# A mixture-of-experts router: its four rounds written out without the fifth, the shared down product in three blocks, and the last batch routed ahead of its second shared half

## The chip, the cores and the metric

One core of a Trainium2 chip runs the whole program. The metric is the device time of one execution in microseconds (us). Engines are named as in the profile: PE (TensorE, with its weight loads as PEld), DVE (VectorE), ACT (ScalarE), POOL (GpSimd) and SP (the queue that issues most DMAs). Each runs its own instructions in order and they wait for one another through counting semaphores.

## The reference, cut to what matters

Four blocks act on x of 4 batches x 256 tokens x 256 features, each with a residual and a layer norm in front: attention over a context, a quantised feed-forward layer, a plain attention over the context, and a mixture of experts. Only the last is touched:

```
logits  = x @ gate_w.T                      # 64 experts
scores  = softmax(logits); top 6 per token
slot    = position of the token within its expert (tokens in order), kept if < 32
buf[e, slot] = x[token]                     # 64 experts x 32 slots
y       = (silu(buf @ w_gate) * (buf @ w_up)) @ w_down
out     = sum over the 6 of weight * y      # back to the tokens
shared  = (silu(x @ sw_gate) * (x @ sw_up)) @ sw_down     # 352 inner features
result  = x + out + shared
```

A token's slot depends on the tokens ahead of it in all earlier batches, so batches are routed one after another, and an expert can start only when the last batch is routed.

## The kernel before, in words

Tokens lie on the 128 partitions, two tiles (t = 0, 1) to a batch. The stages for the first three blocks come first and end at about 292 us. Then comes the **routing loop**, one round for each batch b, and then the **expert loop**, 16 groups of 4 experts.

One round of the routing loop, in PE's order (lines 848 to 890), each step with the semaphore that it waits for:

- the shared gate and up products of tile 0 into banks 4 and 5 and of tile 1 into bank 7 and bank b (L855, 16 matmul rows in the trace); ahead of tile 1 it waits until the slots of the batch before are added up (`d_kept`);
- `turn(b+1)`: the normalised tokens of the next batch transposed (L627), and, once ACT has copied them to `xT` (L997), `logits(b+1)` (L842). In the fourth round this is done for a fifth batch that does not exist: x has two spare tiles of zeros for it;
- the positions within the experts (L867 to L870), which wait for DVE's selection (`d_sel`), ACT's Silu of both tiles (`d_ssg`) and POOL's running count (`d_acc`);
- the gated shared tiles transposed in four blocks of 88 features (L875, waits for DVE's product `d_sh`), copied by ACT to `shT` (L1148), and the shared down product, four blocks for each tile (L881), which stays in bank b, where the experts add to it later;
- `slot info`: 32 small products with a one-hot matrix (L888), which wait for DVE's one-hot matrix (`d_D`) and POOL's weights (`d_rt`).

DVE's order in a round: normalise the next batch (L1198), select the top 6 of both tiles (L1518 to L1522), gate both shared tiles (L1526), turn positions into the one-hot matrix (L1529, L1531, L1533), softmax of the next batch (L1497 to L1505), add the slot info to `kept` (L1539, which sets `d_kept`). ACT's: Silu of two tiles (L1143), copy `xT`, copy two `shT`, Exp of the next batch (L1135).

After the loop one product puts `kept` into expert order (L910, `d_order`); DVE copies it (L1543), makes token numbers (`toki`, L1545), then slot masks, two fills and the slot weights (L1546 to L1552, the last sets `info`). POOL waits for `toki` and gathers the tokens of each group by indirect DMA (L510). PE waits for `info` and for the first gather, transposes it (L906) and runs the groups: gate and up (L922), adding earlier groups to the tokens' banks (L896), transposes (L933, L934), down (L940, L944, which sets `e_dn`).

Expert weights lie in six slots. The first six groups are loaded long before the routing. SP loads a later group g (L378 to L384) when group g - 6 has set `e_dn`. The shared weights are loaded by SP between the stages (L369 to L372). The order within each engine is written out by hand; there is no planner.

Of the kernel before, what the change touches and what calls it, by code (L numbers as in the profile page):

```python
# [13 lines left out]
ALU = mybir.AluOpType  # L14
# [8 lines left out]
P = 128  # L23
# [4 lines left out]
TB = S // P  # L28
# [16 lines left out]
IA, IB = 112, 64  # L45
JS = IS // CE
GE = P // CAP
# [53 lines left out]
def mega_kernel(nc, x_d, ctx_d, seg_d, msk_d, wkvc_d, wdq_d, wuq_d, wqr_d, wuk_d, wkr_d, wuv_d, wo_d,  # L101
# [7 lines left out]
    with ExitStack() as ctx:  # L109
# [13 lines left out]
        def bank(k, n=1):  # L123
            return PS[:, 512 * k:512 * (k + n)]
# [159 lines left out]
        sgu = take(KD * 2 * IS).rearrange("p (a k i) -> p a k i", k=KD, a=2)  # L284
        sdn = take(JS * D, CE).rearrange("p (j n) -> p j n", j=JS)
        gw = take(D, E)
# [30 lines left out]
        DT = take(RING * T // 2).bitcast(BF16).rearrange("p (r t) -> p r t", r=RING)  # L317
        shT = take(TB * JS * P, CE).rearrange("p (t j q) -> p t j q", t=TB, j=JS)
        assert top[0] <= bc_top
# [10 lines left out]
        def _(sp):  # L330
# [40 lines left out]
            sp.dma_start(sgu[:, 1].rearrange("p k i -> p (k i)"), su_d.rearrange("(p k) i -> p (k i)", p=P)).then_inc(on("late_in"), 16)  # L371
            sp.dma_start(sdn[:, :, :], sd_d.rearrange("(j p) n -> p j n", p=CE)).then_inc(on("late_in"), 16)  # L372
            sp.dma_start(m8, msk_d.partition_broadcast(P)).then_inc(on("msk_in"), 16)
# [25 lines left out]
            if stop < "C":  # L399
                sp.wait_ge(on("late_in"), 80)  # L400
                sp.wait_ge(on("msk_in"), 16)
# [114 lines left out]
        def _(pe):  # L516
# [221 lines left out]
            if stop >= "B":  # L738
# [77 lines left out]
                if stop >= "C":  # L816
                    pe.wait_ge(on("late_in"), 80)
# [19 lines left out]
            if stop >= "D":  # L837
# [7 lines left out]

                turn("d", 0, 6, xnb)
                logits(0)
                with pe.Fori(0, B) as b:

                    for t, outs in enumerate(((bank(4), bank(5)), (bank(7), PS[:, ds(b * 512, 512)]))):  # L850
                        if t:
                            pe.wait_ge(on("d_kept"), b + 1)
                        for a in range(2):
                            for k in range(KD):
                                ins = mm(outs[a][:, 0:IS], xT[:, k, t * P:(t + 1) * P], sgu[:, a, k, :],  # L855
                                         start=(k == 0), stop=(k == KD - 1))
                        ins.then_inc(on("d_sgp"), 1)

                    pe.wait_ge(on("d_sub"), b + 1)
                    turn("d", b + 1, 6, xnb)  # L860
                    logits(b + 1)

                    pe.wait_ge(on("d_sel"), b * TB + TB)
                    pe.wait_ge(on("d_ssg"), b * TB + TB)
# [7 lines left out]
                    for t in range(TB):  # L872
                        pe.wait_ge(on("d_sh"), b * TB + (t + 1))
                        for j in range(JS):
                            ins = pe.transpose(bank(4 + t)[0:CE, j * P:(j + 1) * P], sh[:, t, j * CE:(j + 1) * CE], ident)  # L875
                        ins.then_inc(on("d_shTp"), 1)

                    for t in range(TB):
                        pe.wait_ge(on("d_shT"), b * TB + (t + 1))
                        for j in range(JS):  # L880
                            ins = mm(PS[:, ds(b * 512 + t * D, D)], shT[:, t, j, :], sdn[:, j, :],  # L881
                                     start=(j == 0 and t == 0), stop=False, skip_group_check=True)
                        ins.then_inc(on("d_shd"), 1)
# [6 lines left out]
                    ins.then_inc(on("d_info"), 1)  # L890

                def add_slots(u, first, last, done=None):
# [9 lines left out]
                def turn_slots(g, r):  # L902
# [4 lines left out]
                    ins.then_inc(on("e_xTp"), 1)  # L907

                pe.wait_ge(on("d_kept"), B + 1)
                mm(bank(7)[:, 0:NG * RC], regroupb[:, :], kept[:, :, :].rearrange("p g r -> p (g r)"),  # L910
                   start=True, stop=True).then_inc(on("d_order"), 1)

# [42 lines left out]
        def _(act):  # L955
# [176 lines left out]
            if stop >= "D":  # L1132
# [5 lines left out]
                route_exp(0)  # L1138
                with act.Fori(0, B) as b:
                    for t, gate in enumerate((bank(4), bank(7))):  # L1140
# [3 lines left out]
                    turned("d", b + 1, 6)  # L1144
# [22 lines left out]
        def _(v):  # L1167
# [318 lines left out]
            if stop >= "D":  # L1486
# [6 lines left out]
                def scores(b):  # L1493
# [12 lines left out]
                    v.wait_ge(on("d_w"), b + 1)  # L1506

                scores(0)
                with v.Fori(0, B) as b:
                    ch.enter(b, 4 + TB * 3)  # L1510
                    v.wait_ge(on("d_xTp"), b + 1)
                    v.wait_ge(on("xn_out"), b * 16 + 16)
                    normalise(b + 1, 3, "d_xn", pairs=True)
                    v.wait_ge(on("d_acc"), b + 1)
                    for t in range(TB):
# [6 lines left out]
                        ts(selb[:, t, :], rest[:, t, 0:E], -2.0, None, ALU.is_equal).then_inc(on("d_sel"), 1)  # L1522
                    for t in range(TB):
                        v.wait_ge(on("d_ssg"), b * TB + (t + 1))
                        up = PS[:, ds(b * 512, 512)] if t else bank(5)
                        tt(sh[:, t], sh[:, t], up[:, 0:IS], ALU.mult).then_inc(on("d_sh"), 1)  # L1526

# [7 lines left out]
                       slotb[:, :, :].unsqueeze(1).broadcast_to([P, TB * NG, CAP, GE]), ALU.is_equal).then_inc(on("d_D"), 1)  # L1535
                    scores(b + 1)
# [4 lines left out]
                ch.leave(B)  # L1541
# [67 lines left out]
```

## Time and profile before

| | us |
|---|---|
| median of 3 runs | 466.0 (464.84 to 467.87) |
| the profiled execution | 466.15, its span 464.4 |
| routing loop on PE | from about 295.5 to 349.75, four rounds |
| expert loop on PE | from 354.86 to 455.2 |

| engine | busy us | share of the span |
|---|---|---|
| PE | 365.4 | 79% |
| PEld | 256.9 | 55% |
| DVE | 295.1 | 64% |
| ACT | 149.2 | 32% |
| POOL | 170.6 | 37% |

The chain of waits that ended last is 52% PE, 23% DVE, 9% "issue" and 3% DMA. "issue" in the chain is time for which the profile names no releaser. An average over the span hides that the stages have different limits: in this kernel the first stages wait much on DVE, while routing and experts run on PE. PE's granted clock has two levels here, 1.00 of full (2.4 GHz) and 0.50 (1.2 GHz); the means between them in the rows are mixtures in time.

### The profile page before, as it was taken

How to read it: one execution, taken by the hardware profiler on the slowest of the kernel's cores; microseconds unless marked ns; L12 is line 12 of the kernel's file. 1: busy time of each engine (PE TensorE's matmuls, PEld its weight loads, DVE VectorE, ACT ScalarE, POOL GpSimd, SP SyncE). 2: the span in 40 equal slices, each digit the busy share in tenths (PEclk: the TensorE clock that was granted, in tenths of full speed). 3: DMA queues.
4: the chain of work that ended last, by engine and by line, in shares of the span. 5: the costliest groups of instructions: out<-in, count | busy, mean ns of one | idle time of the engine just before them, and what ended most of it. 6: DMA issues, size and time to landing. Idle time of an engine off the chain costs nothing.

```text
span 464.4 us, 7155 instructions
## 1 busy us (share of the span) xinstructions
PE 365.4 (79%) x2511; PEld 256.9 (55%) x2511; DVE 295.1 (64%) x668; ACT 149.2 (32%) x281; POOL 170.6 (37%) x277
## 2 busy tenths in 40 slices
PE   4499970888799796874426777999995999999776
PEld 2476640666686684733223556677772656566445
DVE  2961729688877868579999976755664344444243
ACT  2274330210301206525445361244432222223121
POOL 2057299999999994000000001211124111110000
PEclk9999996899989899786576555599997999999899
DMA  7994100110000000049993006000002699999952
GB/s 187 273 246 115 33 2 0 15 60 0 0 0 1 0 1 1 1 125 298 251 292 68 1 12 196 25 0 23 23 0 59 201 317 297 270 276 257 253 138 90
DMA packets 43402, 51.17 MB, mean 110 GB/s; under 512 B 6257, under 2 KB 40977, under 8 KB 43153
## 3 DMA queue, kind: packets, MB, share of 16 engines
q1 hardware_dynamic: 41761, 47.17, 39.5%
q0 software_dynamic: 1616, 3.68, 3.0%
q8 instruction: 15, 0.25, 0.2%
q14 instruction: 10, 0.08, 0.1%
HBM read 48.73 MB, written 2.10 MB: 109 GB/s over the span
## 4 chain that ended last, share of the span: by engine, by line
PE 52%; DVE 23%; issue 9%; POOL 6%; SPq 4%; ACT 3%; DMA 3%; DVEq 1%; POOLq 0%
PE PS L896 10%; PE PS L922 5%; PE PS L657 5%; PE PS L855 5%; PE PS L881 3%; PE PS L695 2%; PE PS L701 2%; SPq L345 2%; PE PS L644 2%; DVE arena L1321 2%; PE PS L940 2%; PE PS L944 2%; DMA arena<-in_L_xattn_W_qr 2%; POOL raw L437 2%; POOL arena L437 2%
## 5 line engine op out<-in xcount | busy, mean ns | idle before, releaser
L896 PE MATMUL PS<-arena 128*128 128x256 bf16 x432 | 52.7, 273 | 0.0
L481 POOL TENSOR_TENSOR rstd<-ve,cst 128x2 f32 x12 | 8.7, 734 | 110.9 <-DVE ve L1189 110.9
L896 PEld LDWEIGHTS PS<-arena 128*128 128x128 bf16 x432 | 42.4, 98 | 5.0 <-issue 0.4
L510 POOL DMA_INDIRECT arena<-xn_scratch,toki x17 | 16.4, 963 | 62.0 <-PE PS L906 53.8
L1273 DVE TENSOR_TENSOR arena<-PS,cst 128x512 f32<-128x512 f32 x32 | 21.8, 689 | 22.2 <-PE PS L644 20.1
L657 PE MATMUL PS<-arena 128*128 (+1 forms) x128 | 33.2, 418 | 0.0
L1565 DVE TENSOR_SCALAR arena<-PS,wslot 128x256 f32<-128x256 f32 x16 | 7.7, 484 | 39.9 <-PE PS L944 39.9
L644 PE MATMUL PS<-arena 96*128 96x256 f32 x128 | 29.7, 384 | 1.4 <-ACT arena L1002 1.4
L657 PEld LDWEIGHTS PS<-arena 128*128 128x128 f32 x128 | 27.2, 217 | 4.3
L962 ACT COPY arena<-PS 128x512 f32<-128x512 f32 (+3 forms) x34 | 18.8, 553 | 28.3 <-PE PS L616 12.9
L644 PEld LDWEIGHTS PS<-arena 96*128 96x128 f32 x128 | 23.8, 190 | 6.8 <-ACT arena L1002 2.7
L997 ACT COPY xT<-PS 128x512 f32<-128x512 f32 x9 | 5.3, 585 | 56.0 <-PE PS L627 56.0
L922 PE MATMUL PS<-arena 128*32 128x352 f32 x192 | 19.1, 519 | 5.3 <-issue 4.8
L855 PE MATMUL PS<-arena,xT 128*128 128x352 f32 x64 | 22.4, 509 | 0.0
L701 PEld LDWEIGHTS PS<-arena 128*128 128x128 f32 x128 | 17.2, 195 | 6.2 <-issue 5.7
L1161 ACT CAST arena<-arena 128x256 bf16<-128x256 f32 x16 | 6.5, 405 | 42.0 <-DVE arena L1565 42.0
L695 PE MATMUL PS<-arena 96*128 (+1 forms) x32 | 17.5, 628 | 2.2 <-DVE arena L1277 1.2
L751 PE MATMUL PS<-slot,raw 128*128 128x512 bf16 (+3 forms) x64 | 16.2, 429 | 3.4 <-DVE x L1337 2.7
L651 PE MATMUL PS<-cst,arena 128*128 128x128 f32 x64 | 10.7, 321 | 10.3 <-DVE arena L1323 10.3
L627 PE MATMUL PS<-cst,xnb 128*128 128x128 f32 x36 | 6.6, 314 | 15.4 <-DVE xnb L1198 14.7
L1277 DVE TENSOR_TENSOR arena<-arena 128x256 f32<-128x256 f32 x32 | 17.8, 567 | 0.0
L792 PE MATMUL PS<-identb,arena 128*88 128x128 bf16 x64 | 7.3, 282 | 13.0 <-DVE arena L1440 13.0
(273 smaller groups left out, 869.3 us busy)
## 6 DMA issues: line engine op xcount, KB each, us to landing
arena<-in_L_ffn_w_gate SPq DMA_DIRECT2D x12, 704.0 KB, 10.9
arena<-in_L_ffn_w_up SPq DMA_DIRECT2D x12, 704.0 KB, 12.6
arena<-in_L_ffn_w_down SPq DMA_DIRECT2D x12, 448.0 KB, 11.6
arena<-in_L_ffn_w_down SPq DMA_DIRECT2D x24, 128.0 KB, 10.2
slot<-in_L_ffn_w_gate SPq DMA_DIRECT2D x4, 704.0 KB, 11.3
slot<-in_L_ffn_w_up SPq DMA_DIRECT2D x4, 704.0 KB, 12.6
arena<-in_L_xattn_W_o SPq DMA_DIRECT2D x1, 2048.0 KB, 18.1
slot<-in_L_ffn_w_down SPq DMA_DIRECT2D x4, 448.0 KB, 12.1
```

The source lines that it names most:

```text
L437: po.indirect_dma_start(mats[m][3][0:C1, j * D:(j + 1) * D], None, w, bass.IndirectOffsetOnAxis(ap=didx[:, j:j + 1], axis=0)).then_inc(on( ...
L510: po.indirect_dma_start(xs[:, g % RING, :], None, xn_d, bass.IndirectOffsetOnAxis(ap=toki[:, g % NG:g % NG + 1], axis=0)).then_inc(on(f"xs ...
L644: ins = mm(bank(r % 4)[:, i * S:(i + 1) * S], wqr[:, r, i, :], qcT, start=True, stop=True)
L657: ins = mm(bank(5 + 2 * t)[:, 0:D], PT[:, t, r, :], G[:, ds(b, 1), r, :].squeeze(1), start=(r == 0), stop=(r == 7))
L695: mm(o, qcT[:, t * P:(t + 1) * P], U[:, ds(b, 1), h8 * 512:(h8 + 1) * 512].squeeze(1), start=True, stop=False, skip_group_check=True)
L701: ins = mm(o[:, i * P:(i + 1) * P], qcs[:, 4 * h8 + i, t * P:(t + 1) * P], KR[:, ds(b, 1), :].squeeze(1), start=False, stop=(i == 3), skip ...
L855: ins = mm(outs[a][:, 0:IS], xT[:, k, t * P:(t + 1) * P], sgu[:, a, k, :], start=(k == 0), stop=(k == KD - 1))
L896: ins = mm(PS[:, n * D:(n + 1) * D], DT[:, u, n * P:(n + 1) * P], ysp[:, u, q, :], start=False, stop=False, skip_group_check=True)
L922: ins = mm(bank(5)[j * CAP:(j + 1) * CAP, 0:2 * IE].rearrange("p (a i) -> p a i", a=2), bT[:, u, k, j * CAP:(j + 1) * CAP], ring_gu[slot][ ...
L962: cp(out, in_).then_inc(on("w_ev"), 1)
L1273: tt(qtmp[:, r % 2], bank(r % 4).rearrange("p (a t) -> p a t", a=2), cossin, ALU.mult).then_inc(on("a_rope"), 1)
L1277: tt(qcs[:, r - 1, :], qtmp[:, (r - 1) % 2, 0], qtmp[:, (r - 1) % 2, 1], ALU.add).then_inc(on("a_rot"), 1)
```

## The change

The loops over the batches on PE, ACT and DVE are replaced by Python loops, so each round stands as its own instructions; the fifth batch's transpose, logits, softmax and normalisation are gone. The shared down product takes its 352 features in blocks of 128, 128 and 96 instead of four of 88, which also changes how the weight `sdn` is loaded (two DMAs instead of one) and how much ACT copies (384 columns instead of 512). In the first three rounds the next batch's logits stand behind positions and the shared transposes. In the last round the order is another: tile 0's shared products, positions, tile 1's shared products, slot info, and then the rest of the shared work around the product that orders the slots; DVE gates tile 1 behind `toki`. Logits and shared gates of the last batch use other banks. SP's and POOL's code is otherwise the same.

```
+SC = ((0, 128), (128, 256), (256, IS))
...
-            sp.dma_start(sdn[:, :, :], sd_d.rearrange("(j p) n -> p j n", p=CE)).then_inc(on("late_in"), 16)
+            sp.dma_start(sdn[:, 0:2, :], sd_d[0:256, :].rearrange("(j p) n -> p j n", p=P)).then_inc(on("late_in"), 16)
+            sp.dma_start(sdn[0:IS - 256, 2:3, :].squeeze(1), sd_d[256:IS, :]).then_inc(on("late_in"), 16)
...
+                def shared_turn(b, t):
+                    pe.wait_ge(on("d_sh"), b * TB + (t + 1))
+                    for j, (lo, hi) in enumerate(SC):
+                        ins = pe.transpose(bank(4 + t)[0:hi - lo, j * P:(j + 1) * P], sh[:, t, lo:hi], ident)
+                    ins.then_inc(on("d_shTp"), 1)
+
+                def shared_out(b, t):
+                    pe.wait_ge(on("d_shT"), b * TB + (t + 1))
+                    for j, (lo, hi) in enumerate(SC):
+                        ins = mm(bank(b)[:, t * D:(t + 1) * D], shT[0:hi - lo, t, j, :], sdn[0:hi - lo, j, :],
+                                 start=(j == 0 and t == 0), stop=False, skip_group_check=True)
+                    ins.then_inc(on("d_shd"), 1)
...
+                for b in range(B - 1):
+                    for t in range(TB):
+                        shared_in(b, t)
+                    pe.wait_ge(on("d_sub"), b + 1)
+                    turn("d", b + 1, 6, xnb)
+                    pe.wait_ge(on("d_ssg"), b * TB + TB)
+                    positions(b)
+                    for t in range(TB):
+                        shared_turn(b, t)
+                    logits(b + 1)
+                    for t in range(TB):
+                        shared_out(b, t)
+                    slot_info(b)
+
+                last = B - 1
+                shared_in(last, 0)
+                pe.wait_ge(on("d_kept"), B)
+                positions(last)
+                pe.wait_ge(on("d_sub"), B)
+                pe.wait_ge(on("d_sh"), last * TB + 1)
+                shared_in(last, 1)
+                slot_info(last)
+                shared_turn(last, 0)
+                pe.wait_ge(on("d_kept"), B + 1)
+                mm(bank(7)[:, 0:NG * RC], regroupb[:, :], kept[:, :, :].rearrange("p g r -> p (g r)"),
+                   start=True, stop=True).then_inc(on("d_order"), 1)
+                shared_out(last, 0)
+                shared_turn(last, 1)
+                shared_out(last, 1)
...
-                        cp(shT[:, t].rearrange("p j q -> p (j q)"), bank(4 + t)[0:CE, :]).then_inc(on("d_shT"), 1)
-                    route_exp(b + 1)
+                        cp(shT[:, t].rearrange("p j q -> p (j q)"), bank(4 + t)[:, 0:3 * P]).then_inc(on("d_shT"), 1)
+                    if b < B - 1:
+                        route_exp(b + 1)
...
                 v.tensor_copy(toki[:, :], tok[:, :]).then_inc(on("toki"), 1)
+                gated(B - 1, 1)
                 link(stt(tokm[:, :], tok[:, :], -1.0, info[:, :, 2:3].squeeze(2), ALU.add, ALU.add))
```

`shared_in(b, t)`, `positions(b)` and `slot_info(b)` hold the same products as the loop did; `gated(b, t)` is L1526 behind its wait for Silu. In the last round DVE does `gated(3, 0)` only, between the selection and the one-hot matrix.

## Rows read from the trace of the kernel before

**Rows 1.** Stretches: start:end and length, each engine's busy us (x), clock, DMA share, GB/s.

```profile
233.00:239.00 6.00, 2.96 (x31) 2.10 (x29) 5.93 (x9) 3.48 (x4) 0.00 (x0) 1.00 1.09 284
311.10:349.75 38.65, 35.91 (x268) 27.59 (x267) 23.26 (x81) 15.00 (x23) 7.25 (x24) 1.00 0.04 14
354.86:363.02 8.16, 7.70 (x66) 4.09 (x70) 1.13 (x3) 2.72 (x5) 3.51 (x4) 0.76 0.29 82
363.02:431.71 68.69, 68.69 (x721) 40.87 (x720) 29.36 (x72) 19.91 (x60) 10.39 (x11) 1.00 1.06 279
431.71:449.55 17.84, 12.99 (x120) 7.55 (x121) 5.78 (x14) 4.14 (x11) 0.00 (x0) 0.90 0.93 225
```

**Rows 2.** Chain of waits, second round of routing: start us, us, what.

```profile
303.11 0.45 PE PS L627 x4
...
311.10 4.86 PE PS L855 x16
315.96 0.45 PE PS L627 x4
...
316.44 0.59 ACT xT L997
...
317.07 1.10 PE PS L842 x8
...
318.32 0.47 PE PS L875 x4
...
318.81 0.59 ACT arena L1148
...
319.45 3.72 PE PS L881 x16
323.17 0.79 PE PS L888 x32
```

**Rows 3.** Chain of waits, from the last round's end into the first expert group.

```profile
349.85 0.43 DVE raw L1539
...
351.79 2.94 DMA arena<-xn_scratch,toki
...
354.86 0.68 PE PS L906 x2
...
355.98 2.57 PE PS L922 x16
```

**Rows 4.** Chain of waits, late expert groups.

```profile
448.16 1.39 issue
449.55 1.39 PE PS L922 x16
```

**Rows 5.** Timeline of SP: start us, us, engine, line, operation, the first late load.

```profile
363.08 0.39 SPq L378 DMA_DIRECT2D arena<-in_L_ffn_w_gate  x1
```

**Rows 6.** Chain of waits in an early stage, and weight loads grouped: busy us, mean ns.

```profile
166.81 3.46 PE PS L657 x16
...
L881 PEld LDWEIGHTS PS<-arena 88*128 88x128 f32 x45 | 8.4, 190 | 2.0 <-ACT arena L1148 1.0
```

**Rows 7.** Timeline of ACT and DVE in the second round, and the slot weights.

```profile
313.63 0.46 ACT L1143 ACTIVATE raw<-PS 128x352 f32<-128x352 f32 x1 [3.06 <-PE PS L855]
...
314.90 0.20 DVE L1522 TENSOR_SCALAR selb<-raw 128x64 bf16<-128x64 f32 x1
...
316.00 0.46 ACT L1143 ACTIVATE raw<-PS 128x352 f32<-128x352 f32 x1 [1.90 <-PE PS L855]
...
316.61 0.52 DVE L1526 TENSOR_TENSOR raw<-raw,PS 128x352 f32<-128x352 f32 x1 [1.07 <-ACT raw L1143]
...
318.36 0.29 DVE L1529 SCALAR_TENSOR_TENSOR rres<-selb,PS 128x128 f32<-128x128 bf16 x1 [1.23 <-PE PS L870]
...
318.94 2.30 DVE L1533 TENSOR_TENSOR mag<-posb,slotb 128x4096 bf16<-128x4096 bf16 x1
...
353.89 0.29 DVE L1552 TENSOR_REDUCE wslot<-wsel 128x16 f32<-128x192 f32 x1
```

More of the change, by code:

```diff
@@ L45 @@
 IA, IB = 112, 64
-JS = IS // CE
+SC = ((0, 128), (128, 256), (256, IS))
 GE = P // CAP
@@ L284, in mega_kernel @@
         sgu = take(KD * 2 * IS).rearrange("p (a k i) -> p a k i", k=KD, a=2)
-        sdn = take(JS * D, CE).rearrange("p (j n) -> p j n", j=JS)
+        sdn = take(3 * D).rearrange("p (j n) -> p j n", j=3)
         gw = take(D, E)
@@ L317, in mega_kernel @@
         DT = take(RING * T // 2).bitcast(BF16).rearrange("p (r t) -> p r t", r=RING)
-        shT = take(TB * JS * P, CE).rearrange("p (t j q) -> p t j q", t=TB, j=JS)
+        shT = take(TB * 3 * P).rearrange("p (t j q) -> p t j q", t=TB, j=3)
         assert top[0] <= bc_top
@@ L399, in _ @@
             if stop < "C":
-                sp.wait_ge(on("late_in"), 80)
+                sp.wait_ge(on("late_in"), 96)
                 sp.wait_ge(on("msk_in"), 16)
@@ L816, in _ @@
                 if stop >= "C":
-                    pe.wait_ge(on("late_in"), 80)
+                    pe.wait_ge(on("late_in"), 96)
                     pe.wait_ge(on("b_us"), 1 + B * TB)
@@ L844, in logits, with shared_in, positions @@
                     ins.then_inc(on("d_lp"), 1)
[L846 to L861, printed above, removed]
+                def shared_in(b, t):
+                    if t:
+                        pe.wait_ge(on("d_kept"), b + 1)
+                    gate = bank(4) if t == 0 else bank(7) if b < B - 1 else bank(6)
+                    for a, o in enumerate((gate, bank(b) if t and b < B - 1 else bank(5))):
+                        for k in range(KD):
+                            ins = mm(o[:, 0:IS], xT[:, k, t * P:(t + 1) * P], sgu[:, a, k, :],
+                                     start=(k == 0), stop=(k == KD - 1))
+                    ins.then_inc(on("d_sgp"), 1)
+                def positions(b):
                     pe.wait_ge(on("d_sel"), b * TB + TB)
-                    pe.wait_ge(on("d_ssg"), b * TB + TB)
                     pe.wait_ge(on("d_acc"), b + 1)
@@ L871, in _, with slot_info @@
                     ins.then_inc(on("d_posp"), 1)
[L872 to L883, printed above, removed]
+                def shared_turn(b, t):
[9 more added lines that the diff above has]
+                    ins.then_inc(on("d_shd"), 1)
+                def slot_info(b):
                     pe.wait_ge(on("d_D"), b + 1)
@@ L890, in _ @@
                     ins.then_inc(on("d_info"), 1)
+                turn("d", 0, 6, xnb)
+                logits(0)
+                for b in range(B - 1):
[26 more added lines that the diff above has]
+                shared_out(last, 1)
                 def add_slots(u, first, last, done=None):
@@ L907, in turn_slots @@
                     ins.then_inc(on("e_xTp"), 1)
-                pe.wait_ge(on("d_kept"), B + 1)
-                mm(bank(7)[:, 0:NG * RC], regroupb[:, :], kept[:, :, :].rearrange("p g r -> p (g r)"),
-                   start=True, stop=True).then_inc(on("d_order"), 1)
                 pe.wait_ge(on("info"), 1)
@@ L1138, in _ @@
                 route_exp(0)
-                with act.Fori(0, B) as b:
-                    for t, gate in enumerate((bank(4), bank(7))):
+                for b in range(B):
+                    for t in range(TB):
+                        gate = bank(4) if t == 0 else bank(7) if b < B - 1 else bank(6)
                         act.wait_ge(on("d_sgp"), b * TB + (t + 1))
@@ L1143, in _ @@
                         fn(sh[:, t], gate[:, 0:IS], ACT.Silu).then_inc(on("d_ssg"), 1)
-                    turned("d", b + 1, 6)
+                    if b < B - 1:
+                        turned("d", b + 1, 6)
                     for t in range(TB):
@@ L1147, in _ @@
                         act.wait_ge(on("d_shd"), b * TB + 1)
-                        cp(shT[:, t].rearrange("p j q -> p (j q)"), bank(4 + t)[0:CE, :]).then_inc(on("d_shT"), 1)
-                    route_exp(b + 1)
+                        cp(shT[:, t].rearrange("p j q -> p (j q)"), bank(4 + t)[:, 0:3 * P]).then_inc(on("d_shT"), 1)
+                    if b < B - 1:
+                        route_exp(b + 1)
                 act.wait_ge(on("e_xTp"), 1)
@@ L1506, in scores, with gated @@
                     v.wait_ge(on("d_w"), b + 1)
+                def gated(b, t):
+                    v.wait_ge(on("d_ssg"), b * TB + (t + 1))
+                    up = bank(b) if t and b < B - 1 else bank(5)
+                    tt(sh[:, t], sh[:, t], up[:, 0:IS], ALU.mult).then_inc(on("d_sh"), 1)
                 scores(0)
[L1509 to L1513, printed above, removed]
+                for b in range(B):
+                    if b < B - 1:
+                        v.wait_ge(on("d_xTp"), b + 1)
+                        v.wait_ge(on("xn_out"), b * 16 + 16)
+                        normalise(b + 1, 3, "d_xn", pairs=True)
                     v.wait_ge(on("d_acc"), b + 1)
@@ L1522, in _ @@
                         ts(selb[:, t, :], rest[:, t, 0:E], -2.0, None, ALU.is_equal).then_inc(on("d_sel"), 1)
[L1523 to L1526, printed above, removed]
+                    gated(b, 0)
+                    if b < B - 1:
+                        gated(b, 1)
                     v.wait_ge(on("d_posp"), b + 2)
@@ L1535, in _ @@
                        slotb[:, :, :].unsqueeze(1).broadcast_to([P, TB * NG, CAP, GE]), ALU.is_equal).then_inc(on("d_D"), 1)
-                    scores(b + 1)
+                    if b < B - 1:
+                        scores(b + 1)
                     v.wait_ge(on("d_info"), b + 1)
@@ L1540, in _ @@
                     v.wait_ge(on("d_kept"), b + 2)
-                ch.leave(B)
                 v.wait_ge(on("d_order"), 1)
```

## The prediction, made before the changed kernel was run

> **What bounds the kernel now.** I read the stretches first [rows 1]. In the three full-clock rounds of routing (311.10 to 349.75) PE is busy 35.91 of 38.65 us at clock 1.00, DVE only 23.26 and ACT 15.00: the stage is PE's, with small pauses. In the expert stretch up to 431.71 PE is busy without a gap, but DMA is full as well (share 1.06). In the next stretch PE is busy only 12.99 of 17.84 us while DMA runs on at 0.93: the weights of the last groups come late, and the chain shows such a pause as 1.39 us of "issue" ahead of the last group's gate product [rows 4]. So the end is set by the weight stream. That stream starts at 363.08, at once behind group 0's down product [rows 5], and from there never lacks work. Hence the reading on which everything rests: **whatever brings group 0's end forward brings the end forward by as much**, and nothing that only speeds PE inside the expert loop does.
>
> The chain of one round [rows 2] shows what PE is doing: shared products 4.86, transposes 0.45, then PE waits while ACT copies `xT` (0.59, with 0.02 and 0.04 of handing over), logits 1.10, positions 0.15 (to 318.32), four transposes 0.47, a second wait for ACT (0.59), the shared down product 3.72, slot info 0.79: 12.86 in all. Behind the last round [rows 3] PE does almost nothing from the `kept` sum at 349.85 until the first gather has landed at 354.73: 5.01 us from that sum to the first transpose at 354.86.
>
> **Rounds one to three.** I lay the new order on the second round's rows, counted from its start [rows 2, 7].
> - Shared products and `turn` as before: 5.31. Positions now wait for the second Silu (316.00 + 0.46, so 5.36): 5.40 to 5.55.
> - Three transposes instead of four for each tile, 0.47 / 4 each: 0.35. Tile 0 ends at 5.90. Tile 1 waits for DVE's gate, which ends at 317.13, 6.03 in; with 0.05 of handing over it runs to 6.43. What queues behind this wait, logits, would have had to wait anyway until 5.93 for ACT's copy, which is now covered by positions and transposes.
> - Logits 1.10: 7.53. Both copies to `shT` fit beside them; at the old 0.59 the second ends near 7.05.
> - Shared down product: 12 rows instead of 16, at 3.72 / 16 = 0.2325 each, 2.79: 10.32.
> - Slot info 0.79: **11.11**. Its one-hot matrix takes 2.88 us (318.36 to 321.24) behind the gate, so it is ready at about 8.95, the slack being 1.4.
>
> A round saves 1.75: 0.93 is the product, the rest the two waits, less what PE then waits for Silu and gate. Three rounds: **5.25**.
>
> No row shows this product with 128 rows contracted. The nearest [rows 6] is L657, 16 matmuls of the same kind with 128 rows in 3.46, 0.216 each; at that pace the four rounds gain another 0.8. I take 0.2325, the row of the product itself. The weight loads last 0.19 each [rows 6]; 16 of them, 3.04 us, lie within the same 3.72, so they hide beside the running matmuls.
>
> The Trainium skill, TensorE: Matmul & The Clock Gate, Part 3, says that a weight load overlaps running matmuls only where the two use different row groups. By it the loads would not hide and a round would lose; rows 6 disagree for 128 rows and rows 2 for 88, so I give it only the small chance below.
>
> **The last round**, from its start. Tile 0's shared products take half of 4.86: 2.43. Its Silu starts 2.53 in (313.63) and ends at 2.99; DVE starts 0.15 behind a Silu (316.46 to 316.61) and gates in 0.52: 3.66. The selection must be done too: it now ends 4.00 into the round (315.10) with a normalisation ahead that this round does not have, so I put it below 3.1 and keep 0.4 as the bound. Positions lie beside this, and the one-hot matrix follows the gate: 3.69 + 2.88 = 6.57. PE waits at the gate (its bank is needed), 1.1 us idle, then does tile 1's products, 3.71 to 6.14, and waits for the matrix: slot info 6.62 to 7.41. Everything after the `kept` sum is the same chain: 7.51 + 5.01 = **12.52** to the first expert transpose, against 12.86 + 0.10 + 5.01 = 17.97 now. Gain **5.45**.
>
> What stands in that wait now: shared transposes of tile 0 before the ordering product, done before `kept` (7.76 against 7.94); then tile 0's down product (1.40, to about 9.7); gate of tile 1 behind `toki`, about 9.75; transposes, copy, product: 10.1, 10.75, 12.15. That is 0.4 ahead of 12.52; if it slips, it costs what it slips, at most some 0.5. DVE's 0.52 also pushes the slot weights: they end 2.39 behind the gather's start (354.18 against 351.79), then 2.91, and the gather lands at 2.94. A tie, bound 0 to 0.2. Dropped work on DVE and ACT lay beside PE and is costed at nothing. SP issues one DMA more (an issue took 0.39 [rows 5]) long before the weights behind it are read; nothing waits.
>
> **Group 0.** PE came to it after a pause with the clock down (mean 0.76 [rows 1]): gate and up took 2.57 [rows 3] against 1.39 at full clock [rows 4], the transposes 0.68, of which half would go. Without the long pause I expect full clock: 1.18 + 0.34 = **1.5**, bounds 0 and 1.5. For it: with PE busy 2.96 of 6.00 us in short pieces the clock stayed at 1.00 (233 to 239 [rows 1]), and the new last round has no pause over 1.1.
>
> **Sum**: 5.25 + 5.45 + 1.5 = 12.2. From the profiled execution's 466.15 (0.15 above the median of 466.0) that is 453.95: **454**.
>
> **Rivals.**
> - *The clock falls in the last round.* It has pauses of 1.1, 0.5, 0.5 and 0.4 us. For: it did fall ahead of group 0. Against: the 233 to 239 row. If it falls only at the end, group 0's 1.5 is lost: 455.5. If it falls in the first pause, tile 1's products cost 2.4 more, the shared down products, which then set the start of group 0, 2.8 more, and the last batch gains nothing: 460.9.
> - *The weight stream is not tied to group 0* and lands when it lands: the gain becomes more waiting in the last groups, 466. For: share 1.06 for 69 us. Against: its first issue is 0.06 behind group 0.
> - *Weight loads don't hide at full height* (that page's rule as a mechanism): 12 x (0.19 + 0.2325) = 5.07 instead of 2.79, so three rounds lose 0.5 each instead of gaining 1.75, and the last batch's two products reach 14.4 instead of 12.52: about 463. Against: rows 6.
> - *Slower: instruction supply.* The three rounds that repeated a loop now come as fresh code on PE, DVE and ACT. If fetching stops an engine on the chain twice in each, for as long as a small gather takes to land (2.94 [rows 3]), six stops cost 17.6: 471.6; from 4.2 stops on it is slower than before. Against: the first pass through the loop, itself fresh, took 7.99 from the end of its shared products to its end (303.11 to 311.10), the second 8.00 (315.96 to 323.96) [rows 2].
>
> **How the numbers follow.** Forecast 0.76, clock 0.11, stream 0.05, loads 0.03, supply 0.05. Range: below, the faster product (0.8) and the runs' spread (464.84 against 466.0): 451.5. Above, selection 0.4, slips of 0.7, group 0's 1.5 and the spread, which reaches well into the clock case: 459. A difference under 1% (4.7 us) of this kernel can't be told from no change. Faster by more: forecast and clock, 0.87; within: stream and loads, 0.08; slower: supply, 0.05.
>
> **What would show it.** Each step has its mark in the profile after: a round of 11.1 with no pause on PE for `xT` or `shT`; 12 rows of the shared down product in 2.8; the first gather about 9.4 into the last round and the first expert transpose at 12.5; gate and up of group 0 at 1.4; the pauses in the last groups as long as now. It is wrong if the first late weight load moves by 12 and the end by less, if PE pauses between rounds, or if the clock is at 0.50 in the last round.

## The result, and the profile after

The changed kernel took 452.75 us (median of 4 runs, 450.12 to 454.73), the kernel before beside it on the same chip 466.94 (464.84 to 469.95): a ratio of 0.9663, 95% interval 0.9606 to 0.9721. On the 466.0 of the prediction that is 450.3, so the gain is 15.7 us by the ratio, 14.2 by these medians, where 12.2 were forecast; 450.3 lies below the range's lower end of 451.5. The same kernel timed again in five rounds gave 455.11 against 467.15, ratio 0.9717 [0.9679, 0.9756], a gain of 13.2; on 466.0 that is 452.8, inside the range, and the first interval (447.6 to 453.0) reaches into it too. Ratios leave out runs more than 1.5% above the fastest of the same kernel, while medians and extremes hold all runs. The profiled execution took 454.73, its span is 452.6.

Stretches of the kernel after, core 0 (columns as in [rows 1]): rounds two and three, the last round up to the first expert transpose, group 0, the groups that run without a gap, and the groups that wait.

```profile
308.17:329.72 21.55, 21.31 (x168) 16.28 (x168) 15.30 (x54) 10.53 (x17) 5.37 (x16) 1.00 0.08 25
329.72:342.04 12.32, 10.40 (x72) 6.61 (x73) 9.01 (x29) 1.95 (x5) 4.72 (x11) 1.00 0.04 13
342.04:348.65 6.61, 6.14 (x66) 3.72 (x70) 1.13 (x3) 1.43 (x4) 3.82 (x4) 1.00 0.35 102
348.65:411.67 63.02, 63.02 (x660) 37.42 (x660) 26.96 (x66) 18.26 (x55) 10.39 (x11) 1.00 1.06 271
411.67:437.76 26.09, 18.82 (x180) 11.19 (x181) 8.17 (x20) 6.02 (x16) 0.00 (x0) 0.93 0.99 233
```

In a full round PE is now busy 21.31 of 21.55 us: the pauses of [rows 1] are gone. The clock is 1.00 in the last round and in group 0, where it was 0.76. The last two rows are the same picture as before: the late weights run at 1.06 of the DMA engines' share, and PE waits for them in the end (18.82 busy of 26.09).

The chain of waits of the kernel after, from the second round into group 0 (start us, us, what). L853 is the shared gate and up products, L862 positions, L871 the shared transposes, L843 logits, L877 the shared down product, L886 slot info, L1170 Silu, L1176 the copy to `shT`, L1540 the gate, L1566 the one-hot matrix, L936 the expert transpose, L948 gate and up.

```profile
308.17 4.85 PE PS L853 x16
313.04 0.47 ACT raw L1170
...
313.88 0.78 PE PS L871 x6
314.66 0.84 PE PS L843 x8
315.50 2.65 PE PS L877 x12
318.16 0.79 PE PS L886 x32
318.94 4.85 PE PS L853 x16
...
329.72 2.48 PE PS L853 x8
332.22 0.47 ACT raw L1170
332.72 0.52 DVE raw L1540
...
333.73 2.30 DVE mag L1566
...
336.08 0.96 PE PS L886 x32
...
338.00 1.56 PE PS L877 x6
...
340.46 1.56 PE PS L877 x6
342.04 0.42 PE PS L936 x2
...
342.92 1.39 PE PS L948 x16
```

A round is 10.77 (308.17 to 318.94) against 12.86, with one wait left, for the second Silu. In the last round the first wait of the chain is DVE's gate and one-hot matrix, as forecast; at its end PE's own second shared product closes at 342.02, and the expert transpose follows at once.

SP's timeline of the kernel after (start us, us, engine, line, operation), its first late weight load:

```profile
348.71 0.39 SPq L379 DMA_DIRECT2D arena<-in_L_ffn_w_gate  x1
```

It starts 14.37 earlier than in [rows 5], again 0.06 behind group 0's end. But 101.3 us lay between this load and the end of the span before (464.4 - 363.08), and 103.9 lie there now, so the profiled span fell by only 11.8. Where the extra time shows, in the chain of the late groups:

```profile
411.67 1.12 issue
...
418.52 3.51 issue
422.03 2.58 PE PS L948 x16
...
429.39 1.34 issue
...
436.46 1.30 issue
437.76 1.39 PE PS L948 x16
```

Four waits for late weights, 7.27 us in all, where the kernel before had three, 4.85 in all: the 1.39 of [rows 4] and these two.

```profile
431.71 2.33 issue
...
441.30 1.13 issue
```

Behind the wait of 3.51 gate and up ran at half clock (2.58 against 1.39, as in [rows 3]). The length of the wait alone does not decide this: behind 2.33 in the kernel before they took 2.57, behind 3.06 in the second profile of the changed kernel (`a2_again`) 1.39.

### The profile page after: what moved, and what is told of

Same layout as the page of the kernel before. It is cut to its first block, busy times and chain, and to the rows that moved or that the text cites. A ratio compares the mean times of both kernels' runs of the same rounds, so it can differ in the third digit from the quotient of the medians.

```text
span 452.6 us, 6929 instructions
## 1 busy us (share of the span) xinstructions
PE 357.3 (79%) x2472; PEld 251.5 (56%) x2475; DVE 293.2 (65%) x661; ACT 145.4 (32%) x277; POOL 171.5 (38%) x277
## 4 chain that ended last, share of the span: by engine, by line
PE 49%; DVE 25%; issue 10%; POOL 6%; SPq 4%; ACT 3%; DMA 2%; DVEq 1%; POOLq 0%
PE PS L926 10%; PE PS L948 5%; PE PS L658 4%; PE PS L853 4%; PE PS L696 3%; PE PS L702 3%; PE PS L877 2%; SPq L345 2%; DVE arena L1350 2%; DMA arena<-in_L_xattn_W_qr 2%; PE PS L966 2%; PE PS L970 2%; POOL arena L438 2%; POOL raw L438 2%; PE PS L645 2%
## 5 line engine op out<-in xcount | busy, mean ns | idle before, releaser
L658 PE MATMUL PS<-arena 128*128 (+1 forms) x128 | 33.3, 420 | 0.0
L948 PE MATMUL PS<-arena 128*32 128x352 f32 x192 | 17.9, 492 | 7.7 <-issue 7.3
L853 PE MATMUL PS<-arena,xT 128*128 128x352 f32 x64 | 22.0, 498 | 0.9 <-issue 0.9
L702 PE MATMUL PS<-arena 128*128 (+1 forms) x128 | 17.7, 283 | 0.0
```

The lines of the kernel that those rows point to most:

```text
L658: ins = mm(bank(5 + 2 * t)[:, 0:D], PT[:, t, r, :], G[:, ds(b, 1), r, :].squeeze(1), start=(r == 0), stop=(r == 7))
L702: ins = mm(o[:, i * P:(i + 1) * P], qcs[:, 4 * h8 + i, t * P:(t + 1) * P], KR[:, ds(b, 1), :].squeeze(1), start=False, stop=(i == 3), skip ...
L853: ins = mm(o[:, 0:IS], xT[:, k, t * P:(t + 1) * P], sgu[:, a, k, :], start=(k == 0), stop=(k == KD - 1))
L948: ins = mm(bank(5)[j * CAP:(j + 1) * CAP, 0:2 * IE].rearrange("p (a i) -> p a i", a=2), bT[:, u, k, j * CAP:(j + 1) * CAP], ring_gu[slot][ ...
```

## Experiments

The theory: PE sets the routing, each piece saved there starts the late weight stream earlier, and the stream's length then sets the end. Rivals: the stream ends when it ends whatever its start; the written-out code costs fetches; the size of a round's gain comes from something other than the product and the waits. Each ratio is to the kernel before, timed beside it. The intervals of `u2` and `u3` overlap that of the changed kernel, so what these two say of it rests on their traces, not on their times.

**The blocks alone** (`e1_blocks`: the kernel before with three blocks of 128, 128 and 96):

```
-for j in range(JS): transpose(... sh[:, t, j * CE:(j + 1) * CE])     # 4 x 88
+for j, (lo, hi) in enumerate(SC): transpose(... sh[:, t, lo:hi])     # 128, 128, 96
```

> The kernel before with one part of the change alone: the shared down product in blocks of 128, 128 and 96, loop and order as they were. Theory (the parts add up, each worth what it takes off PE's path in a round): 12 instead of 16 products at about 0.22 us with the first one's start kept (2.85 instead of 3.72), one transpose less ahead of ACT's copy (0.12), a narrower copy (0.10): 1.1 us a round, so a round of 11.8 instead of 12.86 and group 0's end 4.4 us earlier than the kernel before (363.08 in its profile, so about 358.7), and the time 4 us shorter. Rival (weight loads do not hide at full height): a round of about 13.4, the time 2 us longer.

Measured: 464.38 against 469.63, ratio 0.9945 [0.9890, 1.0001], which does not quite exclude no change; the trace tells more. A round fell from 12.86 to 11.80, by 1.06, so half of a round's gain is the blocks'. Its chain shows the two waits for ACT still in place, and what stands behind each:

```profile
313.50 0.59 ACT xT L998
...
314.14 1.10 PE PS L843 x8
...
315.79 0.49 ACT arena L1149
...
316.32 2.86 PE PS L882 x12
```

The product of 12 rows takes 2.86 here and 2.65 in the changed kernel, the logits 1.10 here and 0.84 there. It is the same work on the same tiles at clock 1.00; here each begins on a PE that has just waited for a copy.

**The loops written out alone** (`e2_written_out`: all else as before, the fifth batch included):

```
-with pe.Fori(0, B) as b:        # likewise on ACT and DVE
+for b in range(B):
```

> The kernel before with its three loops written out as four plain rounds, order, blocks and the fifth batch kept. Theory: nothing on PE's path changes, rounds of 12.86, group 0's end within 0.5 us of 363.08, time the same. Rival 1 (instruction supply): pauses of some us on PE, DVE or ACT at the starts of rounds, time longer by 1 or more. Rival 2 (the loop's turn cost something on the path): rounds shorter by 0.1 to 0.4, so 0.4 to 1.6 us gained in all.

Measured: 467.96, ratio 0.9978 [0.9931, 1.0025]. Stretches (columns as above): two rounds, and group 0.

```profile
307.21:332.87 25.66, 23.84 (x179) 18.36 (x180) 15.41 (x54) 10.86 (x16) 5.61 (x16) 1.00 0.07 22
350.90:360.10 9.20, 8.74 (x66) 4.62 (x70) 1.13 (x3) 2.72 (x5) 3.46 (x4) 0.67 0.25 73
```

A round is 12.83, as before, with no pause that the kernel before lacks: fetching fresh code costs nothing that shows, and the loop's own turn cost nothing either. The Trainium skill, Runtime: NRT & Kernel Launch, section Instruction fetch mechanics, says that straight code is fetched ahead while the engine runs; this run agrees. Group 0 behind the old pause shows clock 0.67 here and lasts 9.20. It ends at 360.10, outside the 0.5 us around 363.08 that were expected, mostly for what lies ahead of the second round: the routing's first shared products started at 293.26 instead of 295.80 and took 5.96 instead of 7.31.

**Logits ahead of the positions again** (`u2_logits_first`: the changed kernel, one step of PE's order put back):

```
 turn("d", b + 1, 6, xnb)
+logits(b + 1)
 ...
 for t in range(TB): shared_turn(b, t)
-logits(b + 1)
```

> The changed kernel with one part undone: the next batch's logits ahead of positions and shared transposes again in the first three rounds. Theory (the new place of the logits covers ACT's two copies): the wait for xT (0.65) and a short one for shT (0.15) come back and logits cost 1.1 instead of 0.84 because they start on an idle PE: rounds of 11.7 to 11.9 instead of 10.77, group 0's end 2.7 to 3.3 us later than 348.71, time longer by about 3. Rival (the copies would be covered anyway): rounds within 0.2 of 10.77, time the same.

Measured: 458.22, ratio 0.9780 [0.9674, 0.9886]; a round 11.78, 1.01 longer than in the changed kernel. Its chain:

```profile
313.33 0.57 ACT xT L1023
...
313.95 1.10 PE PS L843 x8
...
315.60 0.49 ACT arena L1176
...
316.13 2.86 PE PS L877 x12
```

Both waits come back, and with them both durations, 1.10 and 2.86. Of the 1.01 the longer durations are 0.26 + 0.21 = 0.47, and only the rest, 0.54, is idle time between instructions. The blocks' 1.06 and this 1.01 make up the 2.09 of a round.

**Four blocks of 88 in the new order** (`u1_old_blocks`):

```
-SC = ((0, 128), (128, 256), (256, IS))
+SC = ((0, 88), (88, 176), (176, 264), (264, IS))
```

> The changed kernel with one part undone: the shared down product in four blocks of 88 again. Theory (parts add up as they did alone, 1.05 us a round there): 16 instead of 12 products at 0.22, two transposes more and a wider copy, so rounds of 11.8 to 11.9 instead of 10.77, the last round's chain 0.9 to 1.1 longer, group 0's end about 4.2 us later. Rival (behind the logits the product's length is covered): rounds within 0.3 of 10.77.

Measured: 459.34, ratio 0.9843 [0.9803, 0.9882], where the changed kernel beside it had 0.9717. A round is 11.74, 0.97 longer, and the last round up to the expert transpose 13.56 instead of 12.32. Its chain has the row that the prediction lacked, the old product on a PE that was running:

```profile
316.02 0.84 PE PS L842 x8
316.86 3.51 PE PS L876 x16
```

3.51 for 16 rows of 88, against 3.72 behind a wait: 0.219 a row, and 2.65 / 12 = 0.221 for the taller ones. A row costs the same at either height; 0.21 of the old 3.72 was the start.

**The last round in the others' order** (`u3_last_as_others`):

```
-shared_in(last, 0); positions(last); shared_in(last, 1); slot_info(last)
-shared_turn(last, 0); <order>; shared_out(last, 0); shared_turn(last, 1); shared_out(last, 1)
+shared_in(last, 0); shared_in(last, 1); positions(last)
+shared_turn(last, 0 and 1); shared_out(last, 0 and 1); slot_info(last); <order>
```

> The changed kernel with one part undone: the last round in the order of the other rounds (without a next batch), nothing of it deferred behind the ordering product; the fifth batch stays out. Theory: from the last round's start to the first expert transpose about 15.6 us instead of 12.3, and because PE is idle again until the first gather lands, group 0 at half clock, 8.2 instead of 6.6: group 0's end near 353.5 instead of 348.71, time 4.8 us longer. Rival (the deferred work only moves): the first transpose within 1 us of 12.3 and the time the same. Rival (clock independent of that pause): group 0 stays at 6.6, group 0's end near 352.

Measured: 459.66, ratio 0.9816 [0.9695, 0.9938]. The last round took 15.44 up to the expert transpose (329.12 to 344.56) instead of 12.32, with the gather bare in the chain:

```profile
341.49 2.93 DMA arena<-xn_scratch,toki
...
344.56 0.67 PE PS L935 x2
...
345.68 2.58 PE PS L947 x16
```

Group 0 ran at the lower clock again (mean 0.70, 8.81 against 6.61), so the order of the last round is worth 3.1 + 2.2 = 5.3 us at the first late load. The way from 18.0 to 15.44 is that of the missing fifth batch and the three blocks, which no run here separates in the last round.

**Work in the old pause** (`f1_filler`: the kernel before, with 36 products that nobody reads while the first gather runs):

```
+for _ in range(36):
+    mm(bank(6)[:, 0:NG * RC], regroupb, kept, start=True, stop=True)
 pe.wait_ge(on("info"), 1)
```

> The kernel before with 36 products of 128x256 in bf16, whose results nobody reads, put on PE between the ordering product and the wait for the first gather, some 4 us of work in a pause of 4.2 us. Theory (the pause is what lowers the clock for group 0): clock 1.00 through group 0, group 0 in 6.6 us instead of 8.2, its end 1.5 us earlier (361.5), time 1.5 us shorter. Rival (the clock falls for another reason, or the products hold up the first transpose): group 0's end at 363 or later.

Measured: 468.44, ratio 1.0010 [0.9945, 1.0075]: 1.6 us can't be told from no change in the time. The stretch of group 0 tells it:

```profile
354.40:361.00 6.60, 6.14 (x66) 3.71 (x70) 1.13 (x3) 2.72 (x5) 3.82 (x4) 1.00 0.35 102
```

6.60 at clock 1.00, with everything else as before. So PE's pause is what made group 0 slow, and from the second round's start to the first late load it is 50.41 instead of 51.98, 1.57 less.

**The late loads held back** (`s1_stream_late`: the first waits for group 1; `s4_three_later`: for group 3):

```
-sp.wait_ge(on("e_dn"), g - SLOTS + 1)
+sp.wait_ge(on("e_dn"), g - SLOTS + (2 if g == SLOTS else 1))     # s1
+sp.wait_ge(on("e_dn"), max(g - SLOTS + 1, 4))                    # s4
```

> The changed kernel, the late weight stream held back by one expert group: SP's first late load waits for group 1's down product instead of group 0's. Theory (the end is the stream's start plus a fixed length): the first late load starts 5.7 us later and the time is longer by 5 to 6 us. Rival (the stream is not tied to its start; it has slack or catches up): time longer by under 2 us.

> The changed kernel with the late weight stream held back by three expert groups: the first late load waits for group 3's down product, 17.2 us after group 0's. Theory (the end is the stream's start plus a fixed length): time 16 to 18 us above the changed kernel. Rival (slack or catching up): well under that, 10 us or less.

Measured: `s1` 461.45, ratio 0.9854 [0.9763, 0.9944], its first late load at 354.48; `s4` 475.29, ratio 1.0179 [1.0147, 1.0211], its first late load at 365.86, 17.2 behind its own group 0. By the ratios `s1` lost 6.4 us to the second timing of the changed kernel (8.9 to the first) for a delay of 5.8 behind its own group 0, and `s4`, timed beside that second one, lost 21.6: all of its delay and some more. Nothing in PE's work differs; the chain of `s4` has the pauses in its middle already, and products at the lower clock behind them:

```profile
401.08 3.71 issue
404.79 2.49 PE PS L948 x16
...
412.15 2.56 issue
414.72 2.19 PE PS L948 x16
...
458.84 1.39 PE PS L948 x16
```

So the end does follow a later start, and the rival that the stream ends whatever its start falls. The last group's gate product stands 92.98 behind the first late load here and 89.05 in the changed kernel (437.76 - 348.71), and 14.8 lie behind it in both. What `s4` lost beyond its delay in these profiles is thus 3.9 in the stream, not in the slow products: once its first late load was out, SP waited only 0.3 us more for PE's down products.

**No late loads** (`s2_no_late_loads`: groups 6 to 15 use the weights already in their slots):

```
-for g in range(SLOTS, NG):
-    sp.wait_ge(on("e_dn"), g - SLOTS + 1)
-    load_group(g, g % SLOTS)
```

> The changed kernel without the late weight loads: groups 6 to 15 compute with the weights that the six slots hold already, so the output is that of other weights. Theory (the pauses in the last groups are the stream's): no pause on PE in the last groups, every group 5.73 us, the time about 446 (the 7.3 us of pauses and the one group at half clock gone), and it varies less from run to run than the changed kernel (450.1 to 454.7). Rival (the pauses come from DVE or ACT): the pauses stay and the time is within 2 us of the changed kernel's.

Measured: 445.33 (444.25 to 447.26), ratio 0.9486 [0.9425, 0.9546], with no pause in the late groups, as expected. This is what PE needs when no weight is late: by the ratios the changed kernel still pays some 8 to 11 us to the stream.

**Gate and up weights one step earlier** (`s3_early_gate_up`, and `s3_again` timed in five rounds): they are loaded when the group six before has done its gate and up products, not its down product.

```
 def load_group(g, r):
+    if g >= SLOTS: sp.wait_ge(on("e_gu"), g - SLOTS + 1)
     ... gate, up ...
+    if g >= SLOTS: sp.wait_ge(on("e_dn"), g - SLOTS + 1)
     ... down ...
```

> The changed kernel with the gate and up parts of each late load issued as soon as the slot's gate and up products are done, the down parts as before behind the down product. The stream then starts about 4.3 us earlier (344.3 instead of 348.7 in the changed kernel's profile). Theory (the end follows the stream's start): time 3.5 to 4.5 us shorter than the changed kernel, until PE itself bounds the experts, and the pauses in the last groups shrink by as much. Rival (stream not tied to its start): same time as the changed kernel. Rival (more traffic beside the token gathers delays these): group 1 or 2 waits for its tokens, time longer.

> The changed kernel with the gate and up parts of each late load issued as soon as the slot's gate and up products are done, in more rounds. Theory (the end follows the stream's start): 3.5 to 4.5 us below the changed kernel in the same rounds. Rival (the first 4 us of the stream share the DMA engines with the token gathers and win little): under 1.5 us below it.

> The changed kernel once more, in more rounds and beside the next three. Theory (group 0's end comes 13 to 14.5 us earlier, whatever the execution, and the end follows it but for the scatter of the weight stream's length): group 0 ends 40.5 us after the second round's start, give or take 0.3, and the time is 13 to 15 us below the kernel before (ratio 0.968 to 0.972). Rival (part of the first measured gain was the scatter of few runs): ratio above 0.974.

Measured: 453.43 (446.34 to 456.02) the first time, without an interval; again 452.96, ratio 0.9708 [0.9674, 0.9742], beside 0.9717 [0.9679, 0.9756] of the changed kernel (`a2_again`, 455.11, 451.69 to 460.12). The first late load starts 3.70 earlier (343.49 against 347.19), but 105.5 instead of 102.3 us lie behind it. By the ratios the time is 0.4 us shorter, give or take 2.4, so the rival that put it under 1.5 came in: the start was won and the time was not, a miss for the theory in its plain form. The stretch 352 to 424 shows where it went, first for `a2_again`, then for `s3_again` (columns as above):

```profile
352.00:424.00 72.00, 68.94 (x732) 41.15 (x728) 29.29 (x72) 20.14 (x60) 10.06 (x10) 1.00 1.09 277
352.00:424.00 72.00, 70.19 (x740) 41.45 (x737) 29.40 (x73) 20.12 (x60) 9.45 (x10) 1.00 1.09 267
```

The DMA engines are full in both (1.09), but they moved 267 GB/s instead of 277, some 0.7 MB or 2.6 us less. The stream ran more slowly; it did not stand still.

The stream's length over all kernels with ten late groups, from SP's first late load and the span of each:

| kernel | first late load | span | difference |
|---|---|---|---|
| before | 363.08 | 464.4 | 101.3 |
| after | 348.71 | 452.6 | 103.9 |
| the same again | 347.19 | 449.5 | 102.3 |
| blocks alone | 357.02 | 459.9 | 102.9 |
| written out alone | 360.14 | 466.6 | 106.5 |
| logits first | 350.59 | 458.0 | 107.4 |
| last round as others | 353.43 | 456.0 | 102.6 |
| four blocks of 88 | 352.94 | 458.1 | 105.2 |
| filler | 361.06 | 464.8 | 103.7 |
| held back for group 1 | 354.48 | 457.1 | 102.6 |
| held back for group 3 | 365.86 | 473.6 | 107.7 |
| gate and up earlier | 343.49 | 449.0 | 105.5 |

The starts spread over 22 us and the difference over 6.4, with no order between them. The end is the start plus some 104, give or take 3. In nine of the twelve rows group 0's end moves with the start, so that they cannot tell the stream from PE's own work behind group 0, which without late loads is 94.6 us (445.1 - 350.48 in `s2`); only the two held-back rows and the last one move the stream by itself.

**A seventh group loaded ahead** (`v1_seventh_slot`: the changed kernel, group 6 loaded at the start of the routing, at 295.37, into memory left over: the end of the arena, the spare tiles of x, part of `raw`, `ctxT`; `v2_both`: the same with gate and up one step earlier):

```
+ring_gu.append(take(GU)...); ring_db.append(ctxT)
+spare_da = (x[0:IA, NT:NT + TB, :], raw[0:IA, 1536:1536 + 2 * D] ...)
+load_group(SLOTS, SLOTS)                 # once ctxT and raw are free
-for g in range(SLOTS, NG): ... load_group(g, g % SLOTS)
+for g in range(SLOTS + 1, NG): ... load_group(g, (g - 1) % SLOTS)
```

> The changed kernel with one more group of expert weights (group 6) loaded ahead, during routing, into memory that nothing uses by then, so that nine groups instead of ten are in the late stream. Theory (the end is the stream's start plus its length, 86 to 91 us for ten groups in the profiles so far): the late loads start at group 0's end as before, last 8.7 us less, and the end comes earlier until PE bounds the experts, which the kernel without late loads puts some 9 us below the changed kernel: 6 to 9 us below it, ratio to the kernel before 0.953 to 0.959, and the pauses in the last groups under 2 us in all. Rival (the end is bound by something else in the last groups, or the load beside the routing delays the token stores): ratio within 0.005 of the changed kernel's 0.9717, or a routing round longer than 10.8.

> The kernel of the seventh slot, with the gate and up parts of late loads issued as soon as the slot's gate and up products are done. Theory (PE bounds the experts once nine groups are left): within 1.5 us of the kernel with the seventh slot. Rival (the stream still bounds): 1.5 to 4 us shorter than that.

Measured: `v1` 451.31 (445.84 to 454.33), ratio 0.955 [0.9485, 0.9615], within the 0.953 to 0.959 expected; `v2` 445.53 (445.10 to 446.15), ratio 0.9466 [0.9429, 0.9504]. By the ratios `v2` is 3.9 us below `v1`, not within 1.5: the theory missed and its rival came in, so with nine late groups the stream still costs time in some executions. (The profiled one of `v1`, 445.92, is among its fastest and shows no wait.) The late groups of `v2` in the chain follow one another without a wait:

```profile
423.04 1.32 PE PS L962 x16
424.36 0.37 PE PS L950 x2
...
428.14 0.57 PE PS L984 x8
428.70 1.32 PE PS L962 x16
```

With nine late groups instead of ten and the earlier start, the time is that of the run without late loads (445.53 and 445.33), and the runs lie within 1.05 us of one another where the first four of the changed kernel lay within 4.6. This version beats both kernels, and it shows from the other side that the stream set the end.

## Why the prediction was right or wrong

The mechanism was right in the main, and the gain came out larger than its sum mostly because two durations in it were put in too long. From the traces, against the forecast:

| step | forecast | measured |
|---|---|---|
| a round | 1.75 x 3 = 5.25 | 2.09 x 3 = 6.27 |
| last round to the first expert transpose | 5.45 | 18.0 - 12.32 = 5.7 |
| group 0 | 1.5 | 8.16 - 6.61 = 1.55 |
| sum | 12.2 | 13.5 |
| earlier in the program (not in the forecast) | 0 | 0.9 |
| first late load earlier by | 12.2 | 14.4 |

- **The step that failed is "a round saves 1.75"**, and in it "I take 0.2325, the row of the product itself" and "Logits 1.10". Both durations were read from rows in which PE had just waited for a copy [rows 2], and the new order takes those waits away. Behind running matmuls the logits take 0.84 and the product 2.65, 0.26 and 0.14 less than put in; the shared transposes end 0.06 later than forecast; together 10.77 instead of 11.11. `u2` puts the waits back and gets 1.10 and 2.86 back; `u1` shows the old blocks at 3.51 without the wait. The bound for the product, L657's 0.216 a row [rows 6], was close to the 0.221 found and would have been the better choice; for the logits no bound below 1.10 was set at all, and 3 x 0.26 = 0.8 us were left out of the range. The rows put this start at 0.17 (slot info, 0.96 against 0.79), 0.21 (product) and 0.26 (logits). The Trainium skill, TensorE: Matmul & The Clock Gate, Part 2, gives a single bf16 matmul of N columns at full clock as (398 + N) / 2.4 ns (Single matmul latency) and the gap from one to the next, weight loads left out, as N / 2.4 + 2.5 ns (Back-to-back issue gap); from these two a start would be some 0.16 us, an estimate. The trace agrees that there is such a start, and finds it somewhat longer for the product and the logits.
- **Last round.** The chain went as written: gate, one-hot matrix, slot info, `kept`, order, gather (issued at 339.08, 9.36 into the round; "about 9.4" was forecast). DVE's gate began 0.03 behind Silu instead of 0.15, and the one-hot matrix was 0.08 faster, while slot info on an idle PE took 0.17 more: 12.32 instead of 12.52. "That is 0.4 ahead" did not hold: the two shared down products took 1.56 each instead of 1.40, again a start on an idle PE (6 x 0.221 + 0.23), and PE's own work closed the round at 342.02, in a tie with the slot weights (341.62 + 0.30) and the gather. The slip cost nothing yet, but in this execution the gather is no longer what binds; in `s1`, with the same code up to there, it does again (2.97 in its chain).
- **Group 0** at full clock was right in size, and `f1` shows the cause by itself.
- **What bounds the end** was right in the main: the first late load stays 0.06 behind group 0, a later start is paid in full (`s1`, `s4`), and without the stream 8 to 11 us go (`s2`). It does not hold as sharply as it was put, "by as much". By the prediction's own sign ("the first late weight load moves by 12 and the end by less") it failed in the profiled pair, where the load moved by 14.4 and the span by 11.8; in the second profile these were 15.9 and 14.9. Gate and up weights loaded 3.7 earlier won nothing that shows (`s3`). Wrong was also "the pauses in the last groups as long as now": they grew from 4.85 to 7.27 in the profiled execution and to 6.06 in the second profile. The stream's length is not constant (101.3 to 107.7 in the table), and the range put nothing in for it.
- **The range's lower end** missed for the terms above: 1.3 us more in the sum. It was also worked out a little low: the two terms named for it give 453.95 - 0.8 - 1.16 = 452.0, not 451.5. On which side of it a timing falls is chance, 450.3 the first time and 452.8 the second; that the sum is 1.3 short is not. The other 0.9 lies ahead of the second round and is not the change's: the stage starts 0.19 earlier, and the first round's shared products took 6.64 instead of 7.31 at a mean granted clock of 0.73 instead of 0.66. Over all profiles here, before and after, these products took 5.96 to 7.37 and started between 293.26 and 296.65, which the range did not hold either. What is left between 13.5 and the measured 13.2 and 15.7 lies within their intervals.
- **Rivals.** The clock stayed at 1.00 in the last round. The stream's start is tied to group 0. Instruction supply shows no cost (`e2`). Weight loads hide at full height: 12 rows in 2.65 where loads of 0.19 each, unhidden, would make it 4.9. The trace does not agree with the rule that the prediction took from the Trainium skill, TensorE: Matmul & The Clock Gate, Part 3, and the measurement decides: here loads hide behind products with 96 to 128 rows contracted.

Open: why the full DMA engines move now more and now less, and with it why the stream's length scatters; whether the 3.2 by which it grew when gate and up were loaded 3.7 earlier, and the 3.9 of `s4`, are that scatter or come from the changed start was not tried.

## What to carry to other kernels

A duration read behind a wait has a start in it: when an edit takes the wait away, look for the same work in a row where the engine was already running, and use that as the value, the waiting row as the bound. Where a transfer sets the end, the end follows its start only up to the scatter of its length: here 17.2 us of a later start came through, and 3.7 of an earlier one did not. Put that spread into the range, and measure it over several traces. Once PE's part is tight, take bytes out of the late stream; one group of sixteen loaded ahead into idle memory gave, with an earlier start, as much as having no late loads at all.

## What the runs showed of the hardware

- The same work took PE 0.17 to 0.26 us longer when it began behind a wait: logits 1.10 against 0.84, product 3.72 against 3.51 and 2.86 against 2.65, slot info (bf16, the others fp32) 0.96 against 0.79, all at clock 1.00.
- A row of this fp32 product costs 0.219 with 88 rows contracted and 0.221 with 128.
- Group 0 behind PE's long pause lasted 8.16 to 9.20 us at clock 0.76 to 0.67, and 6.60 to 6.61 without it (`f1`, the changed kernel).
- Waits for weights of 2.33 (before), 3.00 (`a2_again`) and 3.51 us (after) were followed by gate and up at clock 0.50 to 0.51 (2.57 to 2.58 us), waits of 3.06 (`a2_again`) and 3.48 (`s4`) by 1.39 at clock 1.00.
- With ten late groups 101.3 to 107.7 us lie between the first load and the end of the span. Over the same 72 us, at a DMA share of 1.09 in both, 277 GB/s were moved in one execution and 267 in the other. With nine groups and an earlier start PE did not wait in the profiled execution, and six runs lay within 1.05 us.
